# Reordering the setup stage of a one-core decoder layer: when tile 2's gate product, the first down product, the folded biases and some evacuations are issued

### What is the reference?

```python
s = silu(x @ w_gate.T)                       # (1024, 1376)
idx = top_k(-abs(s), 688)                    # the smaller half of each row, by magnitude
s[rows, idx] = 0
x = layernorm(x + (s * (x @ w_up.T)) @ w_down.T)
...
# then cross attention with "interference" blocks folded into Wq, Wk, Wv and their biases,
# and a routed low-rank (LoRA) layer, each with a residual and a layernorm
```

### What was edited?

The program of each engine is put in another order in the setup stage; the work stays the same, but for one short activation on ScalarE ahead of everything.

- TensorE: tile 0's first gate part goes straight after panel 0, in pieces as that panel's units are evacuated; the other panels are spread between the products; tile 1's input is turned later, the folded biases come after tile 1's first gate part. Tile 2's gate goes ahead of the first down product, tile 3's input is turned ahead of both. The last down panel's three units are turned one by one between steps of the first down product. Banks are reassigned to fit.
- ScalarE: a one-column Silu first; silu of tile 0 ahead of its input evacuation for tile 1; all four counts ahead of the transposed product's evacuation for tiles 1 and 2.
- VectorE: the low parts of tiles 1, 2 and 3 are made at other places; tile 1's counts are read ahead of the first product's low parts.
- GpSimd: tile 0's reciprocal square root follows tile 2's thresholds.

```diff
--- before.py
+++ after.py
@@ -243,7 +243,7 @@
         def turned_bank(t, g):
-            return ps[:, g, :]
+            return ps[:, g if t else 3 + g, :]
         score_ps = [ps[:, 0, :], ps[:, 1, :]]
         ptr_ps = [ps[:, 2, :], ps[:, 3, :]]
@@ -362,6 +362,7 @@
         GATE_UP = range(0, unit_end[5])
         GATE, UP = range(0, unit_end[2]), range(unit_end[2], unit_end[5])
         DOWN = range(unit_end[5], unit_end[8])
+        UP_LAST = range(unit_end[4], unit_end[5])
         DOWN_PANELS = [range(unit_end[n - 1], unit_end[n]) for n in (6, 7, 8)]
         REST = range(unit_end[8], len(units_all))
         NUNITS = len(units_all)
@@ -373,6 +374,10 @@
         REST_BANKS = (0, 1, 2, 3, 0, 1, 2, 3, 5, 3, 4, 5, 3, 4, 5, 3, 4, 5, 3, 5, 3, 4, 2)
         def bank_of(u):
+            if u in UP_LAST:
+                return (4, 5, 7, 6)[u - UP_LAST[0]]
+            if u in DOWN_PANELS[2]:
+                return (7, 3, 4)[u - DOWN_PANELS[2][0]]
             if u in GATE_UP or u in DOWN:
                 return (3, 4, 5, 7)[u % 4]
             return REST_BANKS[u - REST[0]]
@@ -555,7 +560,9 @@
                     pool.wait_ge(sm["hT_mm"], 3 * (NT - 1))
                     vx_zeros(0)
                     vx_zeros(1)
-                if t >= 1:
+                if t == 2:
+                    rstd_("v1_done", "r1_done", 0)
+                if t >= 2:
                     rstd_("v1_done", "r1_done", t - 1)
             pool.wait_ge(sm["down_mm"], NT)
@@ -661,7 +668,9 @@
                     pe.wait_ge(sm["xT_lo"], 1)
                 if t == 2:
                     pe.wait_ge(sm["bias_done"], 2)
-                if t >= 3:
+                if t == 3:
+                    pe.wait_ge(sm["xT_lo"], 3)
+                if t >= 4:
                     pe.wait_ge(sm["y1_done"], t - 2)
                 for c in range(KC):
                     ins = nc.tensor.transpose(M0[:, c * P:(c + 1) * P], xs[:, t, c * P:(c + 1) * P], ident[:])
@@ -675,6 +684,8 @@
             def gate_part(t, n):
                 cols = slice(n * 512, min(I, n * 512 + 512))
                 for c in range(KC):
+                    if t == 0 and n == 0:
+                        pe.wait_ge(*evac_of(c))
                     ins = mm3(gate_ps[:, cols], [v[:, c, :] for v in xT2[t % 2]], [v[:, c, cols] for v in wg2],
                               c == 0, c == KC - 1)
                 if n == 2:
@@ -690,14 +701,14 @@
                 if n == 2:
                     ins.then_inc(sm["up_mm"], 1)
-            def gate_up(t):
+            def gate(t):
                 pe.wait_ge(sm["xT_lo"], t + 1)
                 pe.wait_ge(sm["silu_done"], t)
                 for n in range(3):
                     gate_part(t, n)
-                if t + 1 < NT:
-                    x_turn(t + 1)
+
+            def up(t):
                 pe.wait_ge(sm["prod_done"], t)
                 for n in range(3):
                     up_part(t, n)
@@ -706,7 +717,9 @@
             def h_turn_down(t, beside=()):
-                if t + 1 < NT:
+                if t == 0:
+                    pe.wait_ge(sm["prod_done"], 2)
+                elif t + 1 < NT:
                     pe.wait_ge(sm["silu_done"], t + 2)
                 pe.wait_ge(sm["masked"], t + 1)
                 for g in range(3):
@@ -717,7 +730,7 @@
                         m = min(P, I - i0)
                         ins = nc.tensor.transpose(bank[0:m, r * P:(r + 1) * P], prod[t % 2][:, i0:i0 + m], ident[:])
                     ins.then_inc(sm["hT_mm"], 1)
-                pe.wait_ge(sm["xT_lo"], min(t + 3, NT))
+                pe.wait_ge(sm["xT_lo"], 4 if t == 0 else min(t + 3, NT))
                 if t >= 1:
                     pe.wait_ge(sm["y1_done"], t)
                 for c in range(IC):
@@ -728,9 +741,10 @@
                     mm(M0[:, :], hT2[0][0:m, c, :], wdT2[0][0:m, c, :], start=False, stop=False)
                     if beside:
                         beside[c]()
-                    if t == 0 and c == 2:
-                        pe.wait_ge(sm["prod_done"], 2)
-                        panel_units(8)
+                    if t == 0 and 2 <= c <= 4:
+                        if c > 2:
+                            pe.wait_ge(sm["hT_low"], c - 2)
+                        turn_units(DOWN_PANELS[2][c - 2:c - 1], 0)
                     if t == 0 and c == 7:
                         pe.wait_ge(*evac_of(DOWN[-1]))
                 for c in range(IC):
@@ -748,32 +762,33 @@
             x_turn(0)
             panel_units(0)
+            pe.wait_ge(sm["xT_lo"], 1)
+            gate_part(0, 0)
             panel_units(1)
-            pe.wait_ge(sm["xT_lo"], 1)
-            panel_split(0)
-            gate_part(0, 0)
             panel_units(2)
             panel_split(1)
             gate_part(0, 1)
             panel_units(3)
-            panel_units(4)
             panel_split(2)
             gate_part(0, 2)
-            panel_units(5)
-            x_turn(1)
-            pe.wait_ge(*evac_of(last_in(3, len(GATE_UP))))
+            panel_units(4)
+            pe.wait_ge(*evac_of(last_in(3, unit_end[4])))
             panel_split(3)
             up_part(0, 0)
-            interference_blocks()
-            pe.wait_ge(*evac_of(last_in(4, len(GATE_UP))))
+            panel_units(5)
+            pe.wait_ge(*evac_of(last_in(4, unit_end[5])))
             panel_split(4)
             up_part(0, 1)
+            pe.wait_ge(*evac_of(last_in(6, unit_end[5])))
+            x_turn(1)
+            interference_blocks()
             pe.wait_ge(*evac_of(last_in(5, len(GATE_UP))))
             panel_split(5)
             up_part(0, 2)
+            pe.wait_ge(sm["silu_done"], 1)
+            pe.wait_ge(sm["xT_lo"], 2)
+            gate_part(1, 0)
             folded_biases()
-            pe.wait_ge(sm["silu_done"], 1)
-            gate_part(1, 0)
             pe.wait_ge(sm["prod_done"], 1)
             pe.wait_ge(sm["bias_done"], 2)
             panel_units(6)
@@ -784,11 +799,17 @@
             for n in range(3):
                 pe.wait_ge(*evac_of(last_in(3 + n, unit_end[7])))
                 up_part(1, n)
-            for t in range(NT):
-                if 2 <= t + 1 < NT:
-                    gate_up(t + 1)
-                if t < NT - 1:
-                    h_turn_down(t)
+            x_turn(3)
+            gate(2)
+            h_turn_down(0)
+            up(2)
+            h_turn_down(1)
+            for t in range(3, NT):
+                gate(t)
+                if t + 1 < NT:
+                    x_turn(t + 1)
+                up(t)
+                h_turn_down(t - 1)
             def turn4(bank, src, done):
@@ -1151,10 +1172,12 @@
                                                bias=bias[:, 2 * half_ + f:2 * half_ + f + 1])
                 ins.then_inc(sm[done], 1)
+            act.wait_ge(sm["pool_const"], 1)
+            nc.scalar.activation(re[:, 0:1], ident[:, 0:1], ACT.Silu)
             x_evac(0)
             units_hi(act, GATE_UP)
+            silu(0)
             x_evac(1)
-            silu(0)
             for i in range(COUNTS):
                 count(0, i)
             units_hi(act, DOWN_PANELS[0])
@@ -1162,10 +1185,15 @@
             for t in range(NT):
                 if t + 1 < NT:
                     silu(t + 1)
-                    if t + 2 < NT:
+                    if t + 2 < NT and t != 1:
                         x_evac(t + 2)
                     count(t + 1, 0)
                     count(t + 1, 1)
+                if t < 2:
+                    count(t + 1, 2)
+                    count(t + 1, 3)
+                if t == 0:
+                    x_evac(3)
                 if t == NT - 1:
                     act.wait_ge(sm["up_mm"], NT)
                     units_hi(act, WK)
@@ -1177,7 +1205,7 @@
                 h_evac(t)
                 if t == 0:
                     units_hi(act, DOWN_PANELS[2])
-                if t + 1 < NT:
+                if 2 <= t < NT - 1:
                     count(t + 1, 2)
                     count(t + 1, 3)
@@ -1368,6 +1396,7 @@
                 step_(V.tensor_reduce(mcol[:], ident[:].rearrange("p (a m) -> p m a", m=M), AX.X, ALU.add))
                 step_(V.tensor_scalar(mcol[:], mcol[:], float(DK) ** -0.5, None, ALU.mult))
                 step_(V.tensor_scalar(alpha[:], alpha[:], 0.1, None, ALU.mult))
+                x_lo(1)
                 dve.wait_ge(sm["ints_up"], 1)
                 for c in range(KC):
                     r = ps[:, 7, c * M:(c + 1) * M].rearrange("p (a j) -> p a j", a=1).to_broadcast([P, P // M, M])
@@ -1526,7 +1555,6 @@
             x_lo(0)
             units_lo(dve, GATE_UP)
             interference()
-            x_lo(1)
             product(0)
             biases()
             search_count(0)
@@ -1534,17 +1562,22 @@
             search_first()
             units_lo(dve, DOWN_PANELS[1])
             search_second()
+            x_lo(2)
             search_pick()
             apply_mask(0)
             for t in range(NT):
```

(10 more changed lines are left out.)

### What does the profiler show before the change?

The page is one execution under the profiler, slowest core; times in us unless marked ns, Lnnn a source line. Parts: engine busy times, 40 slices in busy tenths (PEclk is TensorE's granted clock), DMA queues, the critical chain, the costliest instruction groups (busy, mean ns, idle before and its releaser), DMA issues.

```text
span 556.0 us, 9009 instructions
## 1 busy us (share of the span) xinstructions
PE 530.5 (95%) x3188; PEld 457.0 (82%) x3188; DVE 384.9 (69%) x939; ACT 267.3 (48%) x497; POOL 111.3 (20%) x286
## 2 busy tenths in 40 slices
PE   3999899999999999999899999999999999999995
PEld 3898787888888888987788998889988899878763
DVE  2568775857777685886576657866587666878855
ACT  3576426163433527425644465345644455545531
POOL 6010103031220304000512031220322202221211
PEclk9999899999999999999999999999999999999998
DMA  8840020000000002723200001000000000000001
GB/s 242 278 166 2 1 77 2 0 1 0 2 1 1 0 1 87 270 24 114 77 1 1 1 1 39 20 2 19 2 2 19 1 3 20 2 19 2 21 0 39
DMA packets 15311, 21.66 MB, mean 39 GB/s; under 512 B 4952, under 2 KB 5464, under 8 KB 15264
## 3 DMA queue, kind: packets, MB, share of 16 engines
q1 hardware_dynamic: 15104, 21.06, 11.5%
q0 software_dynamic: 160, 0.01, 0.2%
HBM read 18.96 MB, written 2.10 MB: 38 GB/s over the span
## 4 chain that ended last, share of the span: by engine, by line
PE 84%; DVE 7%; issue 3%; ACT 2%; DMA 2%; POOL 0%; DVEq 0%; SPq 0%; POOLq 0%; ACTq 0%
PE ps L640 14%; PE ps L642 13%; PE ps L641 13%; PE ps L883 9%; PE ps L910 8%; PE ps L654 4%; PE ps L896 4%; PE ps L727 3%; PE ps L740 3%; PE ps L728 3%; DMA setup_d<-in_L_attn_w_gate 2%; PE ps L796 2%; PE ps L718 2%; PE ps L843 2%; PE ps L867 1%
## 5 line engine op out<-in xcount | busy, mean ns | idle before, releaser
L640 PE MATMUL ps<-ffn_w,ffn_x 128*128 128x512 f32 (+1 forms) x192 | 72.9, 380 | 0.0
L642 PE MATMUL ps<-ffn_w,ffn_x 128*128 128x512 f32 (+1 forms) x192 | 71.1, 370 | 0.0
L1189 ACT ACTIVATE attn_p<-attn_d 128x512 f32<-128x512 f32 x64 | 40.2, 628 | 64.2 <-DVE attn_d L1588 64.2
L641 PE MATMUL ps<-ffn_w,ffn_x 128*128 128x512 f32 (+1 forms) x192 | 71.0, 370 | 0.0
L883 PE MATMUL ps<-attn_d 128*128 128x256 f32 x256 | 67.1, 384 | 1.2 <-ACT attn_d L1224 0.6
L1579 DVE TENSOR_REDUCE smax<-ps 128x8 f32<-128x512 f32 x64 | 44.0, 688 | 30.6 <-PE ps L883 29.7
L1132 ACT ACTIVATE lbT<-ffn_mag,tneg 128x1376 fp8e4<-128x1376 f32 x32 | 46.2, 1443 | 18.1 <-POOL tneg L528 17.1
L883 PEld LDWEIGHTS ps<-attn_d 128*128 128x128 f32 x256 | 44.8, 190 | 8.6 <-issue 3.3
L910 PE MATMUL ps<-attn_vx,attn_d 128*128 128x66 f32 x384 | 49.2, 271 | 0.6 <-DVE attn_m L1614 0.5
L910 PEld LDWEIGHTS ps<-attn_vx,attn_d 128*128 128x128 f32 x384 | 46.6, 192 | 2.3 <-issue 1.2
L1588 DVE TENSOR_TENSOR attn_d<-ps,smax 128x512 f32<-128x512 f32 x64 | 44.3, 692 | 2.2
(11 more groups left out here) (246 smaller groups left out, 1189.8 us busy)
## 6 DMA issues: line engine op xcount, KB each, us to landing
setup_d<-in_L_attn_w_gate SPq DMA_DIRECT2D x2, 1024.0 KB, 9.2
out<-attn_d SPq DMA_DIRECT2D x8, 256.0 KB, 2.0
attn_m<-in_ctx SPq DMA_DIRECT2D x6, 256.0 KB, 2.9
setup_d<-in_L_attn_w_up SPq DMA_DIRECT2D x1, 1024.0 KB, 14.8
setup_a<-in_L_attn_w_up SPq DMA_DIRECT2D x1, 1024.0 KB, 17.1
setup_h<-in_L_attn_w_down SPq DMA_DIRECT2D x1, 1024.0 KB, 14.2
setup_a<-in_L_attn_w_down SPq DMA_DIRECT2D x1, 1024.0 KB, 5.2
xs<-in_x SPq DMA_DIRECT2D x1, 1024.0 KB, 6.2
```

Source lines behind the costliest of these rows:

```text
L640: mm(dst, a[1], b[0], start=first, stop=False)
L641: mm(dst, a[0], b[1], start=False, stop=False)
L642: return mm(dst, a[0], b[0], start=False, stop=last)
L1189: nc.scalar.activation(pr[g % 2], sub[g % 2], ACT.Exp).then_inc(sm["exp_done"], 1)
```

### How long did it take before?

| | |
|---|---|
| time, median of 3 (lowest to highest) | 558.13 us (556.44 to 558.20) |
| the profiled execution's own time | 557.69 us |
| its span | 556.0 us |
| TensorE matmul busy | 530.5 us, 95% of the span |
| VectorE, ScalarE, GpSimd busy | 384.9, 267.3, 111.3 us |
| granted TensorE clock, mean | 0.993 |

### Faster or slower?

Change in run time: -1.1%.

The changed kernel takes 550.90 us (median, 550.78 to 551.02); the kernel before, measured beside it, 557.29 us (555.16 to 558.20). The ratio is 0.9893, 95% interval 0.9869 to 0.9917, so about 6.0 us faster, by 4.6 to 7.3.

What follows compares the result with a forecast made beforehand. The prediction took TensorE, busy for 95% of the span, to bound the kernel. Terms 2.0 + 1.5 + 1.6 = 5.1 us plus 0.2 us from the early part gave 5.3 us, so 552.8 us, range 550.6 to 555.2.

Steps and rivals of the forecast that it cites:

- The three terms of 5.1 us: Around the first down product and tile 3's turn: mask wait 2.0, residual sum wait 1.5, lost clock 1.6 us, all removed.
- a 2.0 us wait for tile 0's mask: Before the first down product: TensorE's 2.0 us wait goes, as tile 2's gate, some 8 us, stands ahead.
- a 1.5 us wait for the first residual sum: Before tile 3's input turn: TensorE's wait of 1.5 us goes, as the turn no longer waits for the sum.
- The clock term: After the mask wait: granted clock 0.59 for 4 us loses about 1.6 us; without the pause it should stay up.
- The early part: Setup with the gate part after panel 0: gives little, about 0.2 us, capped by tile 0's search.
- The wait of 1.5 us for the second gate panel: TensorE's 1.5 us wait for panel 1 is filled by the gate part after panel 0.
- That step: At tile 0's flag sum: flag only 0.9 us early, tile 2's 0.68 us low part joins its chain; about 0.2 us gets through.
- The price of the biases: Folded biases directly ahead of the wait for their copies: cost about 0.9 us, the 0.68 us copy no longer covered.
- The other side that the prediction named: Stalls at biases, flag, last down panel's low parts lower the clock, cost 6 us: 559 us or more; slower 0.02, within 0.3% 0.06.

Runs made afterwards that it cites:

- early half alone: Kernel before plus gate part after panel 0, spread panels, early Silu, tile 0's silu earlier, biases after tile 1's first gate part; 556.14 us, ratio 0.9995.

### Why was the prediction right, and where it was off?

The prediction was 5.3 us faster, 552.8 us; measured were about 6.0 us (4.6 to 7.3) and 550.90 us, near the fast end of its range of 550.6 to 555.2.

**The main cause is the later half of the change: tile 2's gate ahead of the first down product, with tile 3's input turned ahead of both.** With that half alone the kernel took 551.39 us, against 556.82 before and 550.90 with the whole change; with the early half alone 556.14, ratio 0.9995 (0.9974 to 1.0016). From the flag sum of tile 0 to the transposes of tile 1's masked product TensorE needed 32.55 us before and 27.60 us with the later half, whether the early half was there or not:

| kernel (start in us) | search, tile 0 | flag sum, tile 0 | transposes, tile 1 | flag sum to transposes |
|---|---|---|---|---|
| before | 44.74 | 60.42 | 92.97 | 32.55 |
| early half alone | 42.49 | 58.17 | 90.60 | 32.43 |
| before, pause filled with 16 transposes | 43.99 | 59.67 | 90.78 | 31.11 |
| the same with 12, and tile 3's turn in the pause | 41.85 | 57.53 | 86.52 | 28.99 |
| later half alone | 43.97 | 59.65 | 87.25 | 27.60 |
| whole change | 43.15 | 58.84 | 86.44 | 27.60 |

**The three terms of 5.1 us were right in sum.** The prediction had added a 2.0 us wait for tile 0's mask, a 1.5 us wait for the first residual sum, and 1.6 us lost at a lower granted clock behind the first wait. In steps the table gives 32.55 - 31.11 = 1.44 us for the clock, 31.11 - 28.99 = 2.12 us for the sum and 28.99 - 27.60 = 1.39 us for the rest of the mask's wait, 4.95 us together. The second step is larger than the wait of 1.5 us and the third smaller than 2.0, because tile 3's turn (0.60 us) then fills a part of the mask's pause.

**The clock term was shown by adding work.** With sixteen idle transposes in the pause the clock stayed at its higher level (1.00 granted, 2.4 GHz), the eleven transposes after the mask took 1.42 us instead of 2.47, and the kernel became 1.6 us faster (ratio 0.9964, 0.9943 to 0.9986). Before, the 4 us window behind the 1.98 us pause showed 0.59, mostly the lower level. The Trainium skill, "TensorE: Matmul & The Clock Gate", Part 1, says that idleness brings TensorE's clock down to 1.2 GHz and sustained activity lets it up to 2.4; the trace agrees in kind.

**The early part: its size held, but not its reason.** The prediction gave it 0.2 us. The wait of 1.5 us for the second gate panel, which it expected to go, did go; but most of that it saw lost, because tile 0's flag had been ready only 0.9 us before TensorE's sum of it came back, and tile 2's low part (0.69 us) was put into the chain that makes it. That step took the start of the search as fixed, and the flag as the place where the search holds TensorE. The table shows otherwise: in each of its rows the flag sum comes 15.68 or 15.69 us after the start of the search, whether the low part stands in that chain or not. What ties them stands earlier. By the program the second down panel is turned into banks that VectorE must have read for the first down panel's low parts, and these come right behind the first step of the search; the panel's first weight load starts 4.46 or 4.47 us after the search in all six kernels. So a search that starts earlier brings TensorE forward with it, unless TensorE itself is late, as with the biases put back (17.82 us).

The change does start it earlier, on ScalarE: the Silu at the start takes the table load of 1.28 us away from tile 0's silu, and the silu stands ahead of an evacuation (0.63 us). From where ScalarE is done with the gate and up panels, the search starts after 13.35 us before (44.74 - 31.39) and after 12.04 us in the changed kernel (43.15 - 31.11). Without the early Silu the search started at 44.05 us and the flag sum came at 59.72, against 43.15 and 58.84 with it. The Trainium skill, "ScalarE: Activation LUTs", section "What ACT_TABLE_LOAD costs", gives about 1,283 ns for a load; the trace agrees, 1.28 us.

How much of this reaches the kernel's time is not shown. In the four kernels with the early order of before the search started anywhere from 41.85 to 44.74 us, which covers the 42.49 and 43.15 us with the early half. The early half alone gave the ratio 0.9995, and the later half alone (0.9886) took no more time, against the kernel before, than the whole change (0.9893). The times thus agree with 0.2 us, or with nothing, and as the step behind it failed, that agreement is luck.

**The price of the biases was right, and putting them back does not save it.** The prediction charged 0.9 us because the copies of the folded biases are no longer covered; the pause is 0.97 us. With the biases put back in front of tile 1's first gate part the kernel took 552.85 us, 2.0 more: there they wait 2.1 us for VectorE's blocks, and the granted clock falls to 0.70 behind it.

**The remainder is not settled.** The later half accounts for 4.95 us in the traces, the measured ratio means 6.0 us, and the difference of the two medians is 6.4 us. The rest lies inside the interval of 4.6 to 7.3 us and inside the spread of the kernel before, 553.4 to 559.2 us over all its runs. In its profiled execution the first gate panel was turned at 8.20 us; in the seven other traces at 6.90 to 7.18 us, although no edit touches that DMA.

The other side that the prediction named, new stalls that cost 6 us by lowering the clock, did not happen: the one new pause, 0.97 us, left the granted clock at 1.00.

### What carries over to other kernels?

A pause of the busiest engine is to be priced with what follows it: here a wait of 2.0 us cost 1.4 us more in granted clock, and independent work put ahead of the wait took both away. Which wait a piece of work hides depends on what was moved before it: the three terms add up, but singly they came out at 1.4, 2.1 and 1.4 us instead of 1.6, 1.5 and 2.0. Before a gain is called capped by another engine's chain, ask whether the same change also lets that chain start earlier, and where along the chain the busy engine really meets it; a table load in front of a chain's first activation belongs to the chain. A call that looks badly placed may stand where its input comes ready: moving it back cost twice the pause that it was to save.

### What did the runs show of the hardware?

The column of the granted clock does not show all of the slow transposes. Behind the first short wait for DMA the second gate panel's sixteen transposes took 3.30 us in the kernel before, 3.68 us with the later half alone and with the pause filled, and 1.97 us with the pause filled and tile 3 turned in it, always in the same order of work, and 1.91 us in all four kernels with the early half, where TensorE goes from the first panel into a product. The column reads 1.00 in all of them. TensorE's timeline of the later half alone:

```profile
7.07 3.67 PE L659 MATMUL ps<-ident,setup_d 128*128 128x128 f32 x16 [2.30 <-DMA setup_d<-in_L_attn_w_gate]
11.78 3.68 PE L659 MATMUL ps<-ident,setup_d 128*128 128x128 f32 x16 [1.04 <-DMA setup_d<-in_L_attn_w_gate]
```

and of the changed kernel:

```profile
6.91 3.68 PE L661 MATMUL ps<-ident,setup_d 128*128 128x128 f32 x16 [2.18 <-DMA setup_d<-in_L_attn_w_gate]
...
13.67 1.91 PE L661 MATMUL ps<-ident,setup_d 128*128 128x128 f32 x16
```

In the same order of work, tile 0's flag sum came at 57.53 us where the second panel took 1.97 us, and at 59.65 and 59.67 us where it took 3.68 us: what happens in the first 16 us moved all that follows by 2 us here. That this is what spreads the kernels' times is not shown: with the early half alone, whose trace has 1.91 us there, they still spread from 555.38 to 559.79 us. Pauses of 2.0 us (mask) and 2.1 us (blocks) were followed by a lower granted clock, pauses of 0.97 us (biases) and 1.5 us (sum) were not.
